# A graph network's edge layer: three bf16 parts against one f32 product

**Trace summary.** How to read it: one execution, slowest core, us unless ns; L and a number is a source line. 1 busy time by engine, 2 the same in 40 slices (tenths; PEclk the granted TensorE clock), 3 DMA queues, 4 the chain that set the end, 5 groups by cost and what they waited for, 6 DMA issues and landing times. The chain is left out here.

```text
span 2943.4 us, 49546 instructions
## 1 busy us (share of the span) xinstructions
PE 2157.3 (73%) x11558; PEld 1230.8 (42%) x11560; DVE 2154.9 (73%) x4538; ACT 1566.3 (53%) x2754; POOL 1720.5 (58%) x1310
## 2 busy tenths in 40 slices
PE   4588888878898889898898853666666736666566
PEld 3344444446676667676666642111111211111112
DVE  4533344427888888888888876888888578888884
ACT  1133333335555455555554532877777737777785
POOL 7587000005777777777777102777677637777774
PEclk6555555556667576666666665789779857888987
DMA  2255433344444344444444242111111301111000
GB/s 54 91 205 198 166 157 157 159 170 110 109 111 109 106 110 111 110 109 109 109 111 109 68 157 107 78 78 69 53 64 69 137 0 78 78 78 78 0 0 11
DMA packets 148480, 293.24 MB, mean 100 GB/s; under 512 B 35082, under 2 KB 112554, under 8 KB 139930
## 3 DMA queue, kind: packets, MB, share of 16 engines
q1 hardware_dynamic: 120250, 234.39, 22.2%
q0 software_dynamic: 28128, 57.66, 7.7%
HBM read 204.08 MB, written 87.86 MB: 99 GB/s over the span
## 5 line engine op out<-in xcount | busy, mean ns | idle before, releaser
L499 POOL DMA_INDIRECT edge_mem<-table,edge_mem x832 | 890.7, 1071 | 657.9 <-DVEq L904 387.3
L536 POOL TENSOR_TENSOR node_mem<-node_mem 128x896 f32<-128x896 f32 x350 | 727.1, 2088 | 220.6 <-ACT node_mem L629 156.4
L1063 DVE SCALAR_TENSOR_TENSOR node_mem<-ps,edge_mem 128x448 f32<-128x448 f32 x700 | 411.8, 620 | 158.8 <-ACT ps L638 131.3
L638 ACT ACTIVATE ps<-node_mem 128x448 f32<-128x448 f32 x700 | 434.7, 621 | 141.8 <-POOL node_mem L536 90.0
L629 ACT ACTIVATE node_mem<-node_mem 128x448 f32<-128x448 f32 x700 | 458.1, 656 | 0.0
L1216 PE MATMUL ps<-node_mem 128*128 128x100 bf16 x1612 | 384.3, 365 | 61.0 <-issue 60.9
L1335 PE MATMUL ps<-node_mem 128*64 128x448 f32 x700 | 288.4, 667 | 178.0 <-DVE node_mem L1063 151.0
L1038 DVE SCALAR_TENSOR_TENSOR ps<-edge_mem,node_mem,ps 128x448 f32<-128x448 f32 x672 | 416.3, 684 | 0.0
L1335 PE MATMUL ps<-node_mem,x 128*64 128x448 f32 x700 | 285.8, 674 | 174.2 <-DVE node_mem L1063 146.7
L568 ACT COPY edge_mem<-ps 128x400 f32<-128x400 f32 x416 | 170.2, 534 | 371.2 <-PE ps L1216 371.2
L1245 PE MATMUL ps<-edge_mem,node_mem 128*128 x2496 | 305.3, 225 | 84.8 <-PEq L1238 77.8
(11 more groups left out here) (224 smaller groups left out, 2601.1 us busy)
## 6 DMA issues: line engine op xcount, KB each, us to landing
c_dram<-edge_mem SPq DMA_DIRECT2D x52, 1600.0 KB, 5.2
edge_mem<-c_dram SPq DMA_DIRECT2D x14, 5600.0 KB, 16.0
node_mem<-attrs SPq DMA_DIRECT2D x836, 44.0 KB
node_mem<-ds_dram SPq DMA_DIRECT2D x104, 256.0 KB
edge_mem<-table,edge_mem POOLq DMA_INDIRECT x832
table<-edge_mem SPq DMA_DIRECT2D x5, 320.0 KB, 3.9
x<-x SPq DMA_DIRECT2D x1, 768.0 KB
out<-edge_mem SPq DMA_DIRECT2D x1, 768.0 KB
```

The costliest lines, as they stand in the source:

```text
L499: g.indirect_dma_start(ring[:, i % RING, :], None, table, bass.IndirectOffsetOnAxis(src_e[:, i:i + 1], 0)).then_inc(g_sem[q % 4], 16)
L536: g.tensor_tensor(t_s[:, k % 3, :, :], t_s[:, k % 3, :, :], n_s[:, bb % 2, :, :], ALU.subtract).then_inc(sub_done, 1)
L638: a.activation(e_ps(k)[:, h, :], t_s[:, k % 3, h, :], ACT.Exp, bias=as02[:, h, hi:hi + 1], scale=0.8).then_inc(exp_done, 1)
L1063: v.scalar_tensor_tensor(by_win(p_s[:, k % 2, h, :]), by_win(e_ps(k)[:, h, :]), BIG, cblk[bb % NS3][:, :, hi, :], ALU.min, ALU.mult).then_ ...
```

**Old kernel.**

- median of three runs: 2940.05 us (2931.35 to 2945.25)
- profiled execution: 2945.25 us, span 2943.4 us
- PE busy over the span: 2157.3 us (73%)
- DVE busy: 2154.9 us (73%)
- ACT busy: 1566.3 us (53%)
- POOL busy: 1720.5 us (58%)

**Computes.**

```python
def _mlp2(x, W1, b1, W2, b2):
    return jax.nn.silu(x @ W1 + b1) @ W2 + b2
w_ij = _mlp2(edge_attr_8, W_rad1, b_rad1, W_rad2, b_rad2) \
     + _mlp2(edge_attr_16, W_sph1, b_sph1, W_sph2, b_sph2)
alpha = (q[dst] * w_ij * k[src]).sum(-1) / sqrt(8) * edge_weight
out = segment_sum(alpha * v[src], dst) / 32          # all f32
x = layernorm(x + out)
# then a two-layer graph attention over the same edges, and another layer norm
```

**Change tried.** The attributes come once, as 24 f32 rows at partition 0, and `hidden` is one f32 product with the f32 weights. The subtractions, the packing copy, the split of the weights and their semaphores are gone; TensorE waits for the transfer of the attributes itself. Four fewer weight transfers are made. The attribute transfers shrink from 88 to 24 rows.

```diff
-            for dst, s in (*((w_in[r:r + F8, 0:D], w_rad1) for r in A_AT),
-                           *((w_in[r + F8:r + F, D:2 * D], w_sph1) for r in A_AT),
+            for dst, s in ((w_in[0:F8, 0:D], w_rad1),
+                           (w_in[F8:F, D:2 * D], w_sph1),
...
-                    sp.dma_start(attrs_t[A_AT[0]:PA, gb, j * P:(j + 1) * P], attrs[:, ds(chunks[j] * P, P)]
+                    sp.dma_start(attrs_t[:, gb, j * P:(j + 1) * P], attrs[:, ds(chunks[j] * P, P)]
...
-            def pack_attrs(gb):
-                act.wait_ge(parts_a, 1)
-                act.sem_inc(parts_a, -1)
-                a.copy(attrs_b[:, gb, :], top_half(attrs_t[0:PA, gb, :])).then_inc(ab_ready, 1)
...
                     silu(j % 2)
-                    pack_attrs(1 - j % 2)
...
-            link(v.tensor_tensor(w_rest[:, 0, :], w_in[:], top_half(w_in[:]), ALU.subtract))
-            link(v.tensor_tensor(w_rest[:, 1, :], w_rest[:, 0, :], top_half(w_rest[:, 0, :]), ALU.subtract))
-            for s, w in enumerate((w_in[:], w_rest[:, 0, :], w_rest[:, 1, :])):
-                v.tensor_copy(w_in3[:, s, :], top_half(w))
...
-                if make is not None and attrs_too:
-                    attr_rest(j % 2, 1, A_AT[1])
...
-                if make is not None and attrs_too:
-                    attr_rest(j % 2, 2, A_AT[2])
...
-            def attr_rest(gb, n, first):
...
-                at = attrs_t[first:PA, gb, :]
-                v.tensor_tensor(at, at, top_half(at), ALU.subtract).then_inc(chain_a if n == 1 else parts_a, 1)
...
             def hidden(gb):
 
-                pe.wait_ge(ab_ready, 1)
-                pe.sem_inc(ab_ready, -1)
-                for s in range(3):
-                    last = t.matmul(ps[:, HID + gb * BANK:HID + (gb + 1) * BANK], w_in3[:, s, :],
-                                    attrs_b[:, gb, :], start=(s == 0), stop=(s == 2))
-                last.then_inc(hid_mm, 1)
+                pe.wait_ge(at_ready[gb], 16 * G)
+                pe.sem_inc(at_ready[gb], -(16 * G))
+                t.matmul(ps[:, HID + gb * BANK:HID + (gb + 1) * BANK], w_in[:], attrs_t[:, gb, :], start=True, stop=True
+                         ).then_inc(hid_mm, 1)
```

More of the change, by code:

```diff
@@ L35 @@
 TG = 5
-A_AT = (32, 64, 96)
-PA = A_AT[2] + F
 PL = 65
@@ L156, in gnn @@
         stage_xT, o = cut(node_mem, o, [P, 2 * TG * P])
-        attrs_b, o = cut(node_mem, o, [PA, 2, G * P], bf16)
         t12, o = cut(node_mem, o, [P, 2 * G * D])
@@ L168, in gnn @@
         zeros_bf, o = cut(node_mem, o, [1, BANK], bf16)
-        w_in, o = cut(node_mem, o, [PA, P])
-        w_in3, o = cut(node_mem, o, [PA, 3, P], bf16)
+        w_in, o = cut(node_mem, o, [F, P])
         b_in, o = cut(node_mem, o, [P, 1])
@@ L197, in gnn @@
         stage, xT = stage_xT[:, 0:TG * P], stage_xT[:, TG * P:2 * TG * P]
-        attrs_t = stage_xT[0:PA, 0:2 * G * P].rearrange("p (b n) -> p b n", b=2)
+        attrs_t = stage_xT[0:F, 0:2 * G * P].rearrange("p (b n) -> p b n", b=2)
         hid_s = bc_s[:].rearrange("p a n -> p (a n)").bitcast(f32).rearrange("p (a n) -> p a n", a=2)
@@ L207, in gnn @@
         wrow = c_cmp[0:1].rearrange("p a n -> p (a n)").bitcast(f32)
-        w_rest = t12[0:PA, 0:2 * P].rearrange("p (s n) -> p s n", s=2)
         att_prod = t12[:, 2 * P:2 * P + H * C]
@@ L305, in gnn @@
         bd_free = sem("bd_free")
-        chain_a = sem("chain_a")
-        parts_a = sem("parts_a")
-        ab_ready = sem("ab_ready")
         chain_s = sem("chain_s")
@@ L604, in one_hot_nodes @@
                 a.activation(oh_n[:, j, :], d, ACT.Relu, bias=ones[:, 0:1], scale=-1.0).then_inc(ohn_ready, 1)
-            pack_attrs(0)
             one_hot_nodes(0)
@@ L715, in _ @@
             v.memset(w_in[:], 0.0)
-            v.memset(attrs_t[:], 0.0)
             v.memset(b_out[:], 0.0)
@@ L881, in _, with step0 @@
             dve.sem_inc(parts_ready, 1)
-            def step0(gi, slot, j, make=None, finish=True, chain_on=True,
-                      attrs_too=True):
+            def step0(gi, slot, j, make=None, finish=True, chain_on=True):
                 b = WQ + (j % 2) * BANK
@@ L940, in step0 @@
                                         dl_e[:, ds(make * BODY + jn * G + i, 1)], None, ALU.is_equal)
-            def attr_rest(gb, n, first):
[L944 to L949, removed]
-                at = attrs_t[first:PA, gb, :]
-                v.tensor_tensor(at, at, top_half(at), ALU.subtract).then_inc(chain_a if n == 1 else parts_a, 1)
-            for gb in range(2):
-                for n in (1, 2):
-                    attr_rest(gb, n, A_AT[n])
             dve.sem_inc(oh_free, STEPS)
             dve.sem_inc(wq_free, 2)
-            step0(None, None, STEPS - 1, make=0, finish=False, chain_on=False, attrs_too=False)
+            step0(None, None, STEPS - 1, make=0, finish=False, chain_on=False)
             for j in range(1, STEPS):
@@ L1287, in _ @@
             edge_weights(STEPS - 1, tiles[-G:])
-            pe.wait_ge(ab_ready, 1)
-            pe.sem_inc(ab_ready, -1)
+            pe.wait_ge(at_ready[0], 16 * G)
+            pe.sem_inc(at_ready[0], -(16 * G))
             for j in range(3):
@@ L1404, in _ @@
             last.then_inc(o_mm, 1)
-N_WEIGHTS = 28
+N_WEIGHTS = 24
 def kernel(**inputs):
@@ L1421 @@
     a = {k: np.ascontiguousarray(v) for k, v in inputs.items()}
-    attrs = np.zeros((PA - A_AT[0], EP), a["edge_attr_8"].dtype)
-    for r in A_AT:
-        attrs[r - A_AT[0]:][:F8, :E] = a["edge_attr_8"].T
-        attrs[r - A_AT[0]:][F8:F, :E] = a["edge_attr_16"].T
+    attrs = np.zeros((F, EP), a["edge_attr_8"].dtype)
+    attrs[:F8, :E] = a["edge_attr_8"].T
+    attrs[F8:, :E] = a["edge_attr_16"].T
     arrays = {"x": a["x"], "src_rows": rows(a["src"], 0), "dst_rows": rows(a["dst"], DST_PAD),
```

**After the run.** Change in run time: +0.59%.

The kernel takes 2957.3 us (2954.08 to 2960.46, four runs) against 2936.06 us before in the same comparison: a ratio of 1.0059, with a 95% interval of 1.0034 to 1.0085. It is slower by about 21 us. The profiled execution took 2954.08 us, with a span of 2952.3 us.

What follows compares the result with a forecast made beforehand. TensorE was taken to bound the edge stage: 5.0 us a step against 5.1 saves some 23 us over 208 steps, about 45 us if the mean is 4.9; forecast 2,902 us, range 2,845 to 2,955.

Steps and rivals of the forecast that it cites:

- the present mixture: Edge stage: TensorE's clock stays high a third of the time, giving 5.0 us a step against 5.1, saving some 23 us.
- Fewer gaps on TensorE: Edge stage: fewer TensorE gaps may raise the high clock's share; a mean step of 4.9 us would save about 45 us.
- the second half of the sum: Edge stage at the high clock, 2.4 GHz: a step falls from 4.9 to about 4.2 us, busy 4.0 plus 0.2.
- The step at the low level: Edge stage at 1.2 GHz: a step stays near 5.5 us, 0.35 us of idle time paying most of the added product time.
- the addition: TensorE's product in each edge step: f32 instead of three bf16 passes adds 0.4 us at 1.2 GHz, 0.2 at 2.4.
- The sum itself: Edge stage: steps at both clock levels, a third high, average 5.0 us against 5.1; 208 steps save some 23 us.
- The side of slower: Edge stage: clock stays low, added f32 passes bound each step at 5.45 us, kernel about 3,010 us; chance of slower 0.17.
- VectorE no longer matters: Edge stage: without two 690 ns subtractions, VectorE falls from about 4.4 to 3.1-3.5 us a step and stops mattering.
- The cap by the gathers: Edge stage: gathers every 1.35 us, last near 1,628 us, so its end is not before about 1,640 us, 95 us earlier.

**Why the prediction was wrong.**

**The main cause.** The new product addresses 24 partitions (rows) instead of 120, and with it TensorE's granted clock stayed at 0.50 (1.2 GHz) for the whole edge stage; between 800 and 1,300 us it had averaged 0.67. A kernel that differs from the one after only in 96 rows of zeros under the 24 ran at 0.92 there and took 2786.37 us instead of 2957.3. This one property cost 171 us and swallowed all that the change saves elsewhere: with the product left on 120 bf16 rows, removing the same subtractions and packing took the kernel from 2941.43 to 2777.63 us. Why the chip grants less with 24 rows no run shows.

**The step that failed: "With the present mixture, a third of the time high ... Fewer gaps on TensorE may raise the share of the high level".** The prediction took the mixture of the two clock levels as a property of how continuously TensorE works, and kept it or raised it; it did not ask what the fewer rows of the new product would do to the clock. For a product on 120 rows it held: with the subtractions and the packing taken away and the three bf16 passes kept, the clock rose from 0.67 to 0.83. For the product on 24 rows the runs show the opposite: TensorE was busy for 500.00 of 500 us at 0.50. With the mixture fell the second half of the sum, the step of 4.2 us at the high level, since there was no high level left. Where the clock was high (0.92, empty rows added) the step did measure 4.24 us (500 us over 118 steps), so that figure was about right; only the condition for it was not met. The measured 2957.3 us lies just 2 us past the predicted range of 2,845 to 2,955, but that nearness is no support for the forecast: nothing of the faster step behind it took place.

The Trainium skill, page "TensorE: Matmul & The Clock Gate", section "What's actually happening", says that activity releases the throttle and that the clock follows how busy TensorE has recently been. Taken by the busy time that a profile shows, the traces do not agree: 500.00 of 500 us busy at 0.50 with 24 rows, 473.80 of 500 at 0.92 with 120.

**The step at the low level was put at 5.5 us and measured 5.21.** The f32 product takes 2.07 us there (about 2.0 was estimated) and the three bf16 passes of the kernel before 1.49 (about 1.5), so the lengths were right; the addition was put at 0.4 us, though these figures differ by 0.5 to 0.6. Its net cost was not right. At the low level and with 24 rows in both, the f32 product costs 25 to 31 us more than three bf16 passes in the whole kernel (2957.3 against 2932.17 us), and not 0.4 us x 208 = 83 us, because another group of matmuls, which fetches the queries, fills less time beside the longer product: 79.6 us against 126.8 in 500 us.

**The sum itself was off.** Two thirds of 5.5 us and a third of 4.2 are 5.07 us a step, not 5.0; against 5.1, that is a saving of some 6 us in 208 steps and not 23. By its own terms the mixture that was assumed gave little, and the forecast of 2,902 us needed the clock to rise.

**The side of slower had the right mechanism and too large a size.** "The clock stays low throughout, the added f32 passes bound each step at 5.45 us", 3,010 us: the clock did stay low throughout, but the step was 5.21 us, and the loss 21 us instead of 70. It was given a share in a chance of 0.17 for slower, with no reason for why the clock would or would not stay low.

**VectorE no longer matters: right.** Its work fell from 430.84 to 294.28 us in 500 us, and its wait for TensorE's product grew from 101.4 to 304.8 us between 800 and 1,800 us.

**The cap by the gathers: right in kind, off in size.** The prediction held GpSimd's gathers to 1.35 us each, the last at 1,628 us. With 96 rows of zeros added to the product they came faster, 392 in 500 us (1.28 us each), the last began at 1576.77 us, and the stage ended 157 us earlier than before, not at most 95. GpSimd's instruction itself took 974 ns there against 1,044 before. VectorE's subtractions, gone by then, are not the whole reason: with them still in place and only the product on 24 f32 rows it took 1,015 ns, and 996 in the kernel after. What shortens it stays open.

**What to carry to other kernels.**

When a matmul's shape changes, read TensorE's granted clock beside its busy time: a fully busy TensorE can be a TensorE at half speed. In this kernel a long product on few partitions kept the clock low for all the matmuls around it; giving it more rows, even rows of zeros that cost no columns and no transfers, is a cheap thing to try (here it gave 171 us of 2,957). And if a gain rests on a clock level, work out what happens at the other level with the same care, since here the two lay 171 us apart.

**What the runs showed that was not expected.**

The clock followed the rows of the product and not its type or its data. The granted clock of 800 to 1,300 us was 0.50 with 24 rows in all three kernels (f32 2957.3 us, bf16 2932.17 us, f32 with the old work on VectorE 2980.35 us), and 0.83 to 0.92 with 120 rows in all three that had dropped that work (bf16 2777.63 us, f32 2783.7 us, f32 with 96 rows of zeros 2786.37 us). The kernel before, with 120 rows and that work in place, stood between them at 0.67, so the rows are not the only thing that counts. How many rows are enough between 24 and 120 was not tried, and neither was a place of the 24 rows other than partitions 0 and 32, nor more rows in the product's weights or in its data alone.

Where the clock was high, the type of the product hardly showed in the time: f32 over 120 rows took 2783.7 us, three bf16 passes over the same rows 2777.63 us. That does not make it free. In both the last gather began near 1,571 us (1572.30 and 1570.64) and the edge stage ended 9 us behind it, so GpSimd's gathers set the end there, and no longer TensorE.
